# Unused matmuls on zeros in TensorE's waits, in three more stages of a chain of four image layers

### What does this kernel compute?

```python
x = nonlocal_block(x)   # x + softmax(theta(x) phi(x)^T) g(x) w_out: all pixels with all pixels
x = triangle(x)         # attention over (i, j, l), 8 heads; then
                        #   h = layer_norm(x + attn_out @ Wo)
                        #   h = layer_norm(relu(h @ W1 + b1) @ W2 + b2 + h)
x = graph(x)            # 4 graph attention layers with layer norm, then
                        #   layer_norm(concat(outs) @ proj_w.T + proj_b)
x = fourier(x)          # rfft2, two dense layers on 64 channels in 8 blocks with relu and
                        #   softshrink, irfft2, + x
```

### Which lines change?

The triangle stage and the Fourier stage get the tile of zeros as an argument, and TensorE's program gets 131 unused matmuls in sixteen groups at eight places. In the triangle stage: 5 ahead of the output projection's wait; 8, 6, 6 and 12 in the first layer norm, each further group behind a semaphore of ScalarE; and 8, 8, 10 and 14 behind the stage's last matmuls. In the graph stage: 8, 10 and 10 behind its last matmuls. In the Fourier stage: 2 ahead of `dense1`, 2 ahead of `dense2`, 6 ahead of `turn`, 16 ahead of `back_w`. Nothing is removed or reordered.

```diff
--- before.py
+++ after.py
@@ -475,7 +475,7 @@
                     pool.tensor_tensor(to, probs[:, tile_of(c, 0) % PROBS, :] if m == 1 else to, probs[:, tile_of(c, m) % PROBS, :], ALU.add).then_inc(adds_done, 1)
 
 
-def triangle_stage(nc, signals, tokens, turned_or_nodes, k):
+def triangle_stage(nc, signals, tokens, turned_or_nodes, zeros, k):
 
 
 
@@ -770,6 +770,7 @@
                     if u == SUMS_AT[1]:
                         sums_over_j(p, 1)
 
+            idle_columns(pe, ps, 0, zeros, 5)
             pe.wait_ge(half_done, 2 * HH)
             pe.wait_ge(woz_made, 1 + GR)
             for n in range(4):
@@ -787,6 +788,13 @@
                     mm = pe.transpose(ps[0:TT, 2 + n, (t - GT * n) * C:(t - GT * n + 1) * C], yT[0:C, t * TT:(t + 1) * TT], ident[0:C, 0:C])
                 mm.then_inc(y_mm, 1)
 
+            idle_columns(pe, ps, 0, zeros, 8)
+            for n in range(2):
+                pe.wait_ge(squared, n + 1)
+                idle_columns(pe, ps, 0, zeros, 6)
+            pe.wait_ge(rstd_ready, 1)
+            idle_columns(pe, ps, 0, zeros, 12)
+
             def turn_h(c):
                 if c % FT_HALF == 0:
                     pe.wait_ge(h_ready, c // FT_HALF + 1)
@@ -816,6 +824,13 @@
                     for t in range(GT * n, GT * n + GT):
                         mm = pe.matmul(ps[0:TT, 2 + n, (t - GT * n) * C:(t - GT * n + 1) * C], hid[:, t * TT:(t + 1) * TT], w2[:, :], start=True, stop=True)
                     mm.then_inc(f_mm, 1)
+            idle_columns(pe, ps, 0, zeros, 8)
+            pe.wait_ge(rstd_ready, 3)
+            idle_columns(pe, ps, 0, zeros, 8)
+            pe.wait_ge(squared, 4)
+            idle_columns(pe, ps, 0, zeros, 10)
+            pe.wait_ge(rstd_ready, 4)
+            idle_columns(pe, ps, 0, zeros, 14)
 
         def scaled_copy(engine, e, dst, src, scale):
             return engine.activation(dst, src, ACT.Copy, scale=scale) if e == "act" else engine.tensor_scalar(dst, src, scale, None, ALU.mult)
@@ -1508,6 +1523,10 @@
                     turn(L, k, j)
                 wait(xT_out, xt_base(L, k) + NT_)
                 projected(k, L).then_inc(last_mm, 1)
+            idle_columns(pe, ps, GATHER_BANK, zeros, 8)
+            for n in range(2):
+                wait(rstd_ready, LK + n + 1)
+                idle_columns(pe, ps, GATHER_BANK, zeros, 10)
 
         @block.scalar
         def _(act):
@@ -1886,7 +1905,7 @@
     return k, later
 
 
-def fourier_stage(nc, signals, x, ident, k, out):
+def fourier_stage(nc, signals, x, ident, zeros, k, out):
 
 
 
@@ -1954,6 +1973,11 @@
                         pe.wait_ge(out_by[e], copied(e, job - BANKS + 1))
                 return ps[:, job % BANKS, :]
 
+            def idle(name, count):
+
+                bank(name, 0)
+                idle_columns(pe, ps, FIRST[name] % BANKS, zeros, count)
+
             def done(name):
                 for e in ("act", "dve"):
                     if copied(e, FIRST[name] + dict(STAGE)[name]):
@@ -1978,12 +2002,14 @@
                 mm.then_inc(mm_done, 1)
 
             for name, before, src, w in (("dense1", "along_h", S[:, :, :].rearrange("p a b -> p (a b)"), wd[0]), ("dense2", "dense1", S1[:, :], wd[1])):
+                idle(name, 2)
                 done(before)
                 for j in range(2):
                     cols = slice(HALF[0] * j, HALF[0] * j + HALF[j])
                     pe.matmul(bank(name, j)[:, 0:HALF[j]], w[:, :], src[:, cols], start=True, stop=True).then_inc(mm_done, 1)
 
 
+            idle("turn", 6)
             pe.wait_ge(shrunk, 2)
             for j in range(dict(STAGE)["turn"]):
                 at = bank("turn", j)
@@ -2004,6 +2030,7 @@
                 mm.then_inc(mm_done, 1)
 
 
+            idle("back_w", 16)
             done("back_h")
             for j in range(LAST):
                 at = bank("back_w", j)
@@ -2131,9 +2158,9 @@
             return each(loads), each(clears), each(makes)
 
         nonlocal_stage(nc, signals, a["x"], a["nonlocal_w_both"], a["nonlocal_w_g"], a["nonlocal_w_out"], a["identity"], ident, rows, zeros, later)
-        triangle_stage(nc, signals, rows, nodes[:, :], {**tri, "ident": ident})
+        triangle_stage(nc, signals, rows, nodes[:, :], zeros, {**tri, "ident": ident})
         graph_stage(nc, signals, nodes[:, :], rows, ident, zeros, gat)
-        fourier_stage(nc, signals, tokens, ident, fft, out)
+        fourier_stage(nc, signals, tokens, ident, zeros, fft, out)
 
 
 def laid_out(inputs):
```

### What did one profiled run look like?

How to read it: one execution, slowest core, us unless ns; L and a number is a source line. 1 busy time by engine, 2 the same in 40 slices (tenths; PEclk the granted TensorE clock), 3 DMA queues, 4 the chain that set the end, 5 groups by cost and what they waited for, 6 DMA issues and landing times. The chain is left out here.

```text
span 785.9 us, 16744 instructions; the slowest of 8 cores (779.4 to 785.9 us)
## 1 busy us (share of the span) xinstructions
PE 646.1 (82%) x7134; PEld 372.6 (47%) x7134; DVE 491.0 (62%) x739; ACT 337.0 (43%) x666; POOL 255.7 (33%) x178
## 2 busy tenths in 40 slices
PE   8999999999997888899866628787787887793684
PEld 4533433444335667666643415443443443472652
DVE  3836666656566786989983763376374376366325
ACT  3145445444553538666612323427616147412123
POOL 5066675686682001888860002020001020000200
PEclk9969999999997899999998768999999899998658
DMA  3200000000000000000000000000000000000001
GB/s 73 61 15 3 1 1 3 1 1 2 1 1 1 1 2 2 3 3 4 3 3 1 0 1 2 0 2 1 1 2 1 1 1 1 1 1 1 2 1 42
DMA packets 13621, 4.75 MB, mean 6 GB/s; under 512 B 11693, under 2 KB 13549, under 8 KB 13549
## 3 DMA queue, kind: packets, MB, share of 16 engines
q1 hardware_dynamic: 12973, 3.41, 2.1%
q10 hardware_dynamic: 576, 0.28, 0.2%
HBM read 2.89 MB, written 0.80 MB: 5 GB/s over the span
## 5 line engine op out<-in xcount | busy, mean ns | idle before, releaser
L409 DVE TENSOR_REDUCE nl_part<-nl_banks 112x1 f32<-112x448 f32 x196 | 111.5, 617 | 64.4 <-PE nl_banks L218 63.5
L475 POOL TENSOR_TENSOR nl_added<-nl_added,nl_probs 128x448 f32<-128x448 f32 x112 | 127.1, 1135 | 46.0 <-DVE nl_nmax_cols L423 26.0
L380 ACT ACTIVATE nl_probs<-nl_banks 128x448 f32<-128x448 f32 (+1 forms) x175 | 85.8, 542 | 90.6 <-PE nl_banks L270 90.6
L218 PE MATMUL nl_banks<-nl_phi,nl_theta 32*112 32x448 f32 x392 | 115.4, 590 | 1.7 <-DVE nl_part L409 1.7
L261 PE MATMUL nl_banks<-nl_theta,nl_phi 32*128 32x448 f32 x350 | 92.9, 589 | 0.0
L986 POOL TENSOR_TENSOR nodes<-tri_area,tri_v2s 128x1792 f32<-128x1792 f32 x20 | 79.9, 4036 | 15.5 <-ACT tri_area L824 8.8
L986 DVE TENSOR_TENSOR tri_area<-tri_area,tri_banks 128x1792 f32<-128x1792 f32 x36 | 71.0, 2012 | 3.8 <-ACT tri_banks L890 2.2
L1617 POOL TENSOR_TENSOR gat_sq<-tokens 128x896 f32<-128x896 f32 x3 | 5.0, 1679 | 147.2 <-DVE tokens L1710 147.2
L218 PEld LDWEIGHTS nl_banks<-nl_phi,nl_theta 32*112 32x112 f32 x392 | 37.3, 174 | 25.5 <-DVE nl_part L409 18.3
L261 PEld LDWEIGHTS nl_banks<-nl_theta,nl_phi 32*128 32x128 f32 x350 | 30.9, 190 | 37.8 <-ACT nl_probs L380 30.2
L767 PE MATMUL tri_banks<-tri_area,tri_v1s 128*16 128x112 f32 x1152 | 35.4, 264 | 12.1 <-DVE tri_area L986 12.0
(11 more groups left out here) (253 smaller groups left out, 1186.9 us busy)
## 6 DMA issues: line engine op xcount, KB each, us to landing
out_dram<-fft_Y SPq DMA_DIRECT2D x8, 98.0 KB
gat_wvp<-in_graph_wvp_dram SPq DMA_DIRECT2D x2, 192.0 KB
nl_x_in<-in_x_dram SPq DMA_DIRECT2D x1, 320.0 KB
nl_x_in<-in_x_dram SPq DMA_DIRECT2D x1, 304.0 KB
nl_x_in<-in_x_dram SPq DMA_DIRECT2D x2, 128.0 KB, 4.3
gat_wqk<-in_graph_wqk_dram SPq DMA_DIRECT2D x1, 256.0 KB
fft_tab<-in_dft_dram SPq DMA_DIRECT2D x1, 146.0 KB, 2.1
nl_w_both<-in_nonlocal_w_both_dram ACTq DMA_DIRECT2D x1, 128.0 KB, 3.6
```

The costliest lines, as they stand in the source:

```text
L218: mm = pe.matmul(bank[0:TT, 0:NQ], projected[THETA][r:r + D, q:q + TT], projected[PHI][r:r + D, kc * NQ:(kc + 1) * NQ], start=True, stop=True)
L380: act.activation(probs[0:KT[m], i % PROBS, :], ps[0:KT[m], S_BANKS[i % 4], 0:NQ], ACT.Exp).then_inc(probs_ready, 1)
L409: dve.tensor_reduce(part[:, t, kc:kc + 1], ps[0:TT, BANK[n], 0:NQ], AX.X, ALU.max).then_inc(dve_out, 1)
L475: pool.tensor_tensor(to, probs[:, tile_of(c, 0) % PROBS, :] if m == 1 else to, probs[:, tile_of(c, m) % PROBS, :], ALU.add).then_inc(adds_ ...
```

### What were the times without the change?

| | us |
|---|---|
| median of 3 runs (790.33 to 813.94) | 791.06 |
| profiled execution: its own time | 788.38 |
| its span on the slowest core, core 3 | 785.9 |
| spans of the eight cores | 779.4 to 785.9 |
| mean granted TensorE clock, core 3 / all cores | 0.917 / 0.917 to 0.937 |

### What happened to the run time?

Run time went down by 1.4%.

The changed kernel takes 777.86 us (median of 4 runs, 776.92 to 781.37); beside it the kernel before took 790.33, 791.06, 813.79 and 813.94 us. The ratio is 0.9858 with a 95% interval of 0.9832 to 0.9884: 1.4% faster. It rests on two runs of the kernel before; 38 later ones took 785.22 to 791.47 us, with medians of 789.0 and 790.3 in two series, so the gain is not an accident of those two.

The account below looks back on a forecast made before the run. The prediction took TensorE's work behind waits, begun at half clock and on the path, as the bound. Gains less 0.4 us lost summed to 10.6 us, taken as 9, giving 782 us, range 776.5 to 788.

Parts of the forecast that it names:

- the sum: Whole kernel: the gains of all stretches less the losses, 10.6 us, taken as 9 since a hold may fail.
- the output projection's gain: Triangle stage: first quarter takes 4.4 us against 2.64 for later ones; 1.2 of the 1.7 us counted as gained.
- the rate behind `along_w`: Fourier stage, 256 matmuls along the width: 48 in 2 us at 0.5, 42 in 1 us at full; 3.3 us gained.
- the first dense step: Fourier stage: the first dense matmuls stay slow, with no gain counted for them.
- feed-forward: Triangle stage, behind a wait of 11.88 us: first half takes 7.6 us, second 6.0; 1.5 us gained.
- Dense steps and transposes: Fourier stage: second four dense matmuls (3.17 us) and 29 transposes (6.06 us) at 0.5 gain 2.5 us; eviction limits the latter.
- overrun waits: Fourier stage: short waits of 0.7 us are overrun by two fillers at half clock; 0.4 us lost.
- Graph's start: Graph stage: first gathers and projections, at 0.5 until 475.6, gain 1.3 us.
- The forecast's slower case: Fillers do not raise the clock: 16 last about 7 us, fourteen overrun the triangle's end by 2; 796 us.
- Last matmuls: Fourier stage's end, behind a wait of 5.28 us: 1.2 us gained, as VectorE's four additions then pace the end.

Follow-up runs that it names:

- the kernel without the tail: The changed kernel without the 40 unused matmuls behind the triangle stage's last matmuls: 780.41 us, ratio 0.9899 to the kernel before.

### Why was the prediction close in sum and wrong in its parts?

The main cause of the measured outcome is the one that was forecast: bf16 matmuls on zeros in TensorE's waits (the fillers) keep its granted clock at 1.00 (2.4 GHz), or bring it back sooner, and the f32 work behind the wait runs at full instead of half speed. With the same 131 matmuls cut from 512 to 32 columns the kernel took 787.75 us, 0.9976 of the kernel before, and every stretch was back at its time of before, but for the two dense steps on one core of eight; with 512 columns it took 777.86, 0.9858 of it. The forecast was 782 us in a range of 776.5 to 788, and the time lies in the range, at its fast end.

What failed are sizes in the sum: the cut of its total from 10.6 to 9 us, the output projection's gain, counted at less than half (1.2 us for 2.50), the rate behind `along_w` (3.3 us forecast, 2.31 measured), the first dense step, taken as staying slow (it gained 1.41), and two terms put at nothing, the overrun at the triangle's end (0.92 us lost) and the later falls of the clock inside the graph stage. That the uncut sum of 10.6 met the measured 10.7 is luck: 2.6 us that it had too low at the projection, the feed-forward and the dense steps stand against 2.6 that it had too high elsewhere.

- **The sum.** The forecast added up the stretches to 10.6 us gained and took 9, since a hold might fail somewhere and "other cores are less slowed". The mean span of the eight cores fell by 10.7. The cut was wrong: core 3, from which the rows were read, was less slowed than most in the output projection (12.15 us against a mean of 13.18) and in the feed-forward (7.58 against 8.10). Its mean clock was the lowest, which says nothing of one stretch.
- **Output projection, forecast 1.2 us, measured 2.50; feed-forward, 1.5 and 2.08.** Both terms were mis-sized by that same reading of one core. Half clock lasted for 3.0 us of the projection on core 3 and for up to 5.9 on the others. Of the 1.7 us that core 3 showed only 1.2 were counted, as the five fillers ahead of it were thought too few, but the clock read 1.00 throughout the projection on all cores.
- **`along_w`, forecast 3.3 us, measured 2.31.** The rates of its 256 matmuls were taken from the counts of two windows, 48 in 2 us at half clock and 42 in 1 us at full. Such a count holds also the instructions that straddle an edge of the window, and they weigh more in a short one: at full clock throughout, 256 matmuls take 7.59 us, 34 a us and not 42, while the window of 1 us still shows 42. Comparing durations of whole groups would have avoided it.
- **Dense steps and transposes, forecast 2.5 us less 0.4 for overrun waits, measured 2.84.** The total is near, the parts are not. The forecast that the first dense matmuls stay slow was wrong: that step gained most, 1.41 us, as the clock was up already when it began on seven of the eight cores. The 29 transposes, 6.06 us in the row read, ran at full speed on six of eight cores before (4.25 us from their start to the next step's), so there was little to gain. Runs with parts of the change show two causes: with the graph's end fillers alone the second dense step gains its 0.8 us on all cores and the first is short on one core only, as it is with the fillers cut to 32 columns; with the Fourier stage's own alone the first gains 1.1 and the second 0.8. Nor were two fillers in a wait of 0.7 us a loss: where they ran at half clock they cost 0.1 us.
- **Graph's start, forecast 1.3 us, measured 1.06 for the whole stage on average, but from 2 us gained to 2.4 lost.** The first 80 gathers do take 1.38 us, for 2.39 on core 3 before. The forecast took the rest of the stage as unchanged. It is the same work, but the clock falls in it at other points: six cores took 242.0 to 242.9 us and two 246.2, where all took 243.8 to 244.8 before. With the triangle's fillers alone, the same program up to here, five cores took 246.2 and the average was 0.3 above that of before. So the 1.06 is partly the luck of one execution.
- **Triangle's end.** The sum had no cost for it. The clock fell 0.1 to 0.7 us behind the start of the last fourteen fillers, so that they took 4.88 us and held the barrier up by 0.92. The forecast's slower case named this overrun (at 2 us) but tied it to fillers that do not raise the clock. They cost the overrun and raise it all the same: cut from fourteen to six the end is back at 17.4 us, the graph stage grows to 247.0, and the kernel takes 782.63 us, 0.9914 of the kernel before. Beside the kernel before the 40 fillers of this end bought nothing: end and graph stage together take 261.8 and 263.2 us in two kernels with them, and 261.9 before.
- **Last matmuls, forecast 1.2 us, measured 1.15.** Right, and for the reason given: VectorE's four additions, which on core 3 waited 0.40 us for TensorE between the first and the second before, now follow one another without a wait (4.12 us for the four).

That the graph stage's time changes with nothing changed in it is shown by the kernel without the 40 fillers at the triangle's end (780.41 us, ratio 0.9899): its graph stage begins behind an idle TensorE as before, yet takes 247.5 us instead of 244.5. The clock's changes lie elsewhere against the same work: it falls 3.1 to 3.7 us behind the triangle's last matmuls, for 1.0 to 1.7 before, and comes back 3.2 to 9.8 us behind the first gather, for 4.0 to 4.7. Why they lie elsewhere is argued and not shown. The page "TensorE: Matmul & The Clock Gate" of the Trainium skill, Part 1, section "What's actually happening", says that the activity window behind the clock runs freely and does not restart with a kernel, so that the point of change depends on where a matmul meets it. The traces agree as far as they go: on cores 0 and 5 of the changed kernel the same work, 139 us into the stage, is at 1.00 and at 0.50, and the stage takes 242.78 and 246.22 us.

What stays open is which points of time are good ones. With all the triangle's fillers the seven cores on which half clock ended 1.54 to 1.56 us ahead of the first gather took 246.2 us and the nine others, with 1.04 to 1.66, took 242.0 to 243.0. But no run moved the start alone in steps, and the time of a core's own start does not decide it: in the kernel before the first gather comes between 465.6 and 471.8 us, and the stage takes 243.8 to 244.8 on every core.

### What carries over to other kernels?

Unused matmuls in a wait pay where f32 work of TensorE on the path follows it, and they must be wide: 512 columns held the clock here and 32 did nothing, and no width between was run. Look for stretches at 0.50 behind a wait, on every core and not on the slowest alone, and count the gain from durations of whole groups at either clock. Size the last group ahead of a barrier by what it does to the stage behind it, since with 0.92 us of overrun the kernel was 0.6% faster than with the group cut to fit; and compare with no fillers there at all, as the whole group of 40 brought nothing over the kernel before. A change of a few us ahead of a long stage moves the clock's falls inside that stage, by -2.5 to +6 us here, so judge a filler by whole runs, with part of the fillers taken out, and not by its own stretch.

### What did the runs show of the hardware that was not expected?

- The granted clock can fall while TensorE is shown busy all the time: from 745 to 749 us, in `along_h`, with 64-row outputs of 29 columns, it is busy 4.00 of 4.00 us at a mean clock of 0.59 in the kernel with the Fourier fillers alone. The work itself hardly noticed: its 116 matmuls take 7.17 us in the kernel before, at half clock for most of them, and 7.13 in the changed one at full. The traces do not show what paces them.
- The same stretch in the changed kernel keeps 1.00 (741 to 745 us of core 2, all of it in `along_h`). What differs ahead of it is that `along_w` ran at full clock. With the graph's end fillers alone it did so too, and the clock held through most of `along_h` and fell at its end.

```profile
741.00:745.00 4.00, 4.00 (x72) 4.00 (x70) 0.00 (x0) 0.58 (x1) 0.00 (x0) 1.00 0.00 0
```

- The clock can also stay at 0.50 with TensorE busy for 6.00 of 6.00 us (468 to 474 us in the kernel without the tail): one us of the graph's own fillers, gathers of 49 columns and f32 projections did not bring it back in that time, where fourteen 512-column bf16 fillers in a row did so within their 4.88 us.
